# Layer-3 mixture of experts: from nine dense passes to 39 sorted tiles of 256 token rows

**Profile.** How to read it: one execution, slowest core, us unless ns; L and a number is a source line. 1 busy time by engine, 2 the same in 40 slices (tenths; PEclk the granted TensorE clock), 3 DMA queues, 4 the chain that set the end, 5 groups by cost and what they waited for, 6 DMA issues and landing times. The chain is left out here.

```text
span 3550.0 us, 74091 instructions
## 1 busy us (share of the span) xinstructions
PE 3141.1 (88%) x25690; PEld 2483.1 (70%) x25690; DVE 2262.7 (64%) x4255; ACT 2179.9 (61%) x5916; POOL 580.1 (16%) x842
## 2 busy tenths in 40 slices
PE   7999985768857995999999899998899998799998
PEld 5888874746634563888888688886788886377776
DVE  5777772436653553877777577776566665377776
ACT  4777762134633443655555577776676777489997
POOL 2222213630110110100100122221222220011110
PEclk9999996888968996999999899999999999799999
DMA  8000002523204220000000000000000000000000
GB/s 154 15 0 0 0 0 45 175 87 100 72 6 117 60 59 22 18 9 9 18 1 0 7 0 0 0 0 0 1 0 0 0 0 1 0 18 12 12 6 24
DMA packets 125962, 93.39 MB, mean 26 GB/s; under 512 B 49336, under 2 KB 106880, under 8 KB 125792
## 3 DMA queue, kind: packets, MB, share of 16 engines
q1 hardware_dynamic: 119984, 73.88, 8.5%
q0 software_dynamic: 5808, 17.24, 1.5%
HBM read 64.02 MB, written 31.27 MB: 27 GB/s over the span
## 5 line engine op out<-in xcount | busy, mean ns | idle before, releaser
L1653 DVE TENSOR_TENSOR f_h_lo<-f_h,f_h_hi 128x512 fp32r<-128x512 f32 x576 | 409.2, 713 | 112.9 <-ACT f_h_hi L1608 110.9
L1507 PE MATMUL score<-f_x_hi,f_w_hi 128*128 (+1 forms) x832 | 351.4, 422 | 13.9 <-DVE f_x_lo L1626 13.9
L1509 PE MATMUL score<-f_x_lo,f_w_hi 128*128 (+1 forms) x832 | 326.8, 393 | 0.0
L1508 PE MATMUL score<-f_x_hi,f_w_lo 128*128 (+1 forms) x832 | 325.3, 391 | 0.0
L1598 ACT ACTIVATE f_silu<-score 128x512 f32<-128x512 f32 x256 | 153.3, 599 | 220.5 <-PE score L1509 220.4
L748 ACT ACTIVATE work_layer<-work_layer 128x128 f32<-128x128 f32 x512 | 199.1, 397 | 123.0 <-DVE work_layer L694 123.0
L748 ACT ACTIVATE work_attention<-work_attention 128x128 f32<-128x128 f32 x512 | 199.0, 396 | 123.2 <-DVE work_attention L694 123.2
L1075 DVE TENSOR_REDUCE work_layers<-score 128x4 f32<-128x512 f32 x256 | 165.0, 687 | 137.3 <-PE score L989 137.0
L1647 DVE TENSOR_TENSOR f_h<-score,f_silu 128x512 f32<-128x512 f32 x256 | 176.4, 689 | 112.5 <-PE score L1509 110.5
L748 ACT ACTIVATE work_attention<-score,work_attention 128x128 f32<-128x128 f32 x512 | 183.3, 387 | 98.3 <-DVE work_attention L694 98.3
L675 DVE COPY work_attention<-bank 128x512 f32<-128x512 f32 x128 | 88.5, 691 | 233.7 <-PE bank L597 233.7
(11 more groups left out here) (389 smaller groups left out, 7978.6 us busy)
## 6 DMA issues: line engine op xcount, KB each, us to landing
qk_rows<-work_layers SPq DMA_DIRECT2D x16, 512.0 KB, 4.6
work_layers<-qk_rows SPq DMA_DIRECT2D x128, 64.0 KB
o_rows<-work_layers SPq DMA_DIRECT2D x128, 64.0 KB
work_layers<-o_rows SPq DMA_DIRECT2D x32, 256.0 KB, 3.4
raw_experts<-in_L_ffn_We SPq DMA_DIRECT2D x16, 256.0 KB, 2.9
work_layers<-token_rows SPq DMA_DIRECT2D x23, 129.0 KB, 2.5
token_rows<-expert_rows SPq DMA_DIRECT2D x23, 128.0 KB, 5.4
work_layer<-in_x SPq DMA_DIRECT2D x8, 256.0 KB, 3.3
```

What stands on the lines that cost most here:

```text
L1507: pe.matmul(bank, wh[:, at:at + P], hi, start=first, stop=False)
L1508: pe.matmul(bank, wl[:, at:at + P], hi, start=False, stop=False)
L1509: return pe.matmul(bank, wh[:, at:at + P], lo, start=False, stop=last)
L1653: dve.tensor_tensor(slot(hl, j), slot(h, j % NH), slot(hh, j).bitcast(F32), ALU.subtract).then_inc(lo_ready, 1)
```

**Starting point.**

| what | value |
|---|---|
| time, median of 3 | 3554.29 us (3549.61 to 3556.1) |
| the profiled execution's own time | 3552.01 us |
| its span in the profile | 3550.0 us |
| TensorE matmul busy | 3141.1 us (88%), 25690 instructions |
| VectorE busy | 2262.7 us (64%) |
| ScalarE busy | 2179.9 us (61%) |
| GpSimd busy | 580.1 us (16%) |
| DMA | 93.39 MB, mean 26 GB/s |

**Computes.**

```python
E, K, I, C = 8, 2, 512, 128
xf = x.reshape(-1, C)                        # 4096 tokens
logits = relu(xf @ Wr1 + br1) @ Wr2 + br2
gates = softmax(logits, axis=-1)
tg, ti = top_k(gates, K)
tg = softmax(tg / K, axis=-1)
out = silu(xf @ Ws1 + bs1) @ Ws2 + bs2       # shared expert
for e in range(E):
    h = silu(xf @ We1[e] + be1[e]) @ We2[e] + be2[e]
    w = sum(tg * (ti == e), axis=-1)         # zero for 6 of the 8 experts
    out = out + w[:, None] * h
x = x + tanh(g_ffn[3]) * out
```

**Change tried.** The layer-3 route, the dense feed-forward and the store become one function, `sparse_top2`. It computes the same picks, sorts the 8,192 pairs of token and pick by expert into 39 tiles of 256 rows, and scatters every token row twice to DRAM (64 indirect transfers), each with its own place in the result and its weight in two more columns. While the scatters run, TensorE, ScalarE and VectorE compute the shared expert and the biases be2 for all tokens in float32 and turn x back to token rows. Then 39 tiles run: weights are gathered by an indirect transfer, the rows are turned, the two products follow in float32, the result is multiplied by the weight of its row and is scattered to its place. At the end both results of every token are read back, added to x and stored. The expert weights are copied to DRAM rows beside the second attention of layer 3, and the tiles in DRAM are zeroed beside the attention of layer 0. In the plan of layer 0 the places of unused rows of layer 3 are written too, and the token ids are copied by 8 instructions instead of 32. The diff, cut to its core:

```diff
+            sp.wait_ge(k.sp3_zero_in, 16 * nt3)
+            sp.wait_ge(spare_ready, 2)
+            sp.dma_start(k.sp3_x_d[:, P:P + 1].rearrange("(n p) o -> p (n o)", n=nt3 * SH), spare3,
+                         allow_slow_non_contiguous=True).then_inc(k.sp3_spare_in, 16)
...
-            for b in range(B):
-                dve.tensor_copy(stage[b // TPG][:, b % TPG * R + P:(b % TPG + 1) * R], ids[:, b:b + 1]).then_inc(ids_ready, 1)
+            step(dve.tensor_scalar(spare3, iota[:, 0:nt3 * SH], float(P), None, ALU.mult))
+            dve.tensor_scalar(spare3, spare3, part, float(2 * T), ALU.add, ALU.add).then_inc(spare_ready, 1)
+            for g in range(G):
+                dve.tensor_copy(stage[g].rearrange("p (i c) -> p i c", i=TPG)[:, :, P],
+                                ids[:, TPG * g:TPG * (g + 1)]).then_inc(ids_ready, 1)
...
+def sparse_top2(nc, k, name, nt, d, out):
...
+    NW, NX, NY, NM = 5, 5, 4, 8
+    W, R, MAXT = 2 * J * P + J, ROW2, T // TS
...
+    sums = [[stage[m][g][:, 0:GT] for g in range(G)] for m in range(2)]
+    SHB, SYB = [k.bank[i] for i in (1, 2, 5, 6)], [k.bank[i] for i in (7, 3)]
+    X, Y = k.bank[0], SYB
...
+    with nc.Block() as block:
+        @block.gpsimd
+        def _(pool):
+            def fetch(t):
+                if t >= NW:
+                    pool.wait_ge(y_done, t - NW + 1)
+                pool.indirect_dma_start(wt[t % NW], None, k.sp3_w_d[:, :],
+                                        bass.IndirectOffsetOnAxis(expert_i[:, t:t + 1], 0)).then_inc(w_in[t % NW], 16)
+            def send(t):
+                pool.wait_ge(y_ready, t + 1)
+                for s in range(SH):
+                    pool.indirect_dma_start(k.sp3_y_d[:, :], bass.IndirectOffsetOnAxis(home[t % NM][:, s:s + 1], 0),
+                                            ys[t % NY][:, s * P:(s + 1) * P], None).then_inc(y_out[t % NY], 16)
...
+            pool.wait_ge(k.sp3_w_in, k.sp3_w_n)
+            pool.wait_ge(k.sp3_spare_in, 16)
+            pool.wait_ge(marks_ready, 4 * G)
+            pool.wait_ge(places_ready, 1)
+            for b in range(B):
+                g, i = b // TPG, b % TPG
+                if i == 0:
+                    pool.wait_ge(staged, 2 * (g + 1))
+                for m in range(2):
+                    pool.indirect_dma_start(k.sp3_x_d[:, :], bass.IndirectOffsetOnAxis(slot_i[m][:, b:b + 1], 0),
+                                            stage[m][g][:, i * R:(i + 1) * R], None).then_inc(scattered, 16)
+            for t in range(nt + 3):
+                if t < nt:
+                    fetch(t)
+                if t >= 3:
+                    send(t - 3)
+        @block.sync
+        def _(sp):
+            sp.dma_start(be2, d["L3_ffn_be2"]).then_inc(be2_in, 16)
+            sp.wait_ge(scattered, 16 * 2 * B)
+            for t in range(nt):
+                if t >= NX:
+                    sp.wait_ge(y_ready, t - NX + 1)
+                sp.dma_start(xs[t % NX].rearrange("p (s r) -> p s r", s=SH),
+                             k.sp3_x_d[t * TS:(t + 1) * TS, :].rearrange("(s p) d -> p s d", s=SH)).then_inc(x_in[t % NX], 16)
+            for i in range(NY):
+                sp.wait_ge(y_out[i], 16 * SH * len(range(i, nt, NY)))
+            for g in range(G):
+                for m in range(2):
+                    at = m * T + g * GT
+                    sp.dma_start(sums[m][g].rearrange("p (i d) -> p i d", i=TPG),
+                                 k.sp3_y_d[at:at + GT, :].rearrange("(i p) d -> p i d", i=TPG)).then_inc(rows_in[g], 16)
+        @block.tensor
+        def _(pe):
...
+            def shared_first(g):
+                for j in range(J):
+                    if g >= 1:
+                        pe.wait_ge(sh_ready, J * (g - 1) + j + 1)
+                    pe.matmul(SHB[j], ws1[:, j * P:(j + 1) * P], tokens(k.xn_t, g * GT, GT),
+                              start=True, stop=True).then_inc(sh_done, 1)
+            def shared_second(g):
+                if g >= 2:
+                    pe.wait_ge(res_ready, g - 1)
+                for j in range(J):
+                    pe.wait_ge(sh_ready, J * g + j + 1)
+                    ins = pe.matmul(SYB[g % 2], ws2[:, j * P:(j + 1) * P], sh[g % 2][:, j, :], start=j == 0, stop=j == J - 1)
+                ins.then_inc(sy_done, 1)
+            def turn(t):
+                pe.wait_ge(x_in[t % NX], 16 * (t // NX + 1))
+                if t >= 1:
+                    pe.wait_ge(x_ready, t)
+                for s in range(SH):
+                    ins = pe.transpose(X[:, s * P:(s + 1) * P], xs[t % NX][:, s * R:s * R + P], k.ident[:, :])
+                ins.then_inc(tr_done, 1)
+            def first(t):
+                pe.wait_ge(w_in[t % NW], 16 * (t // NW + 1))
+                pe.wait_ge(x_ready, t + 1)
+                for j in range(J):
+                    if t >= 1:
+                        pe.wait_ge(h_ready, J * (t - 1) + j + 1)
+                    pe.matmul(SHB[j][:, 0:TS], wt[t % NW][:, j * P:(j + 1) * P], xt[t % 2], start=True, stop=True).then_inc(h_done, 1)
+            def second(t):
+                if t >= 2:
+                    pe.wait_ge(y_ready, t - 1)
+                pe.wait_ge(h_ready, J * (t + 1))
+                for s in range(SH):
+                    for j in range(J):
+                        ins = pe.matmul(Y[t % 2][:, s * P:(s + 1) * P], ht[t % 2][:, j, s * P:(s + 1) * P],
+                                        wt[t % NW][:, (J + j) * P:(J + j + 1) * P], start=j == 0, stop=j == J - 1)
+                ins.then_inc(y_done, 1)
...
+            for g in range(G):
+                if g >= 2:
+                    pe.wait_ge(staged, 2 * (g - 1))
+                for i in range(TPG):
+                    at = g * GT + i * P
+                    ins = pe.transpose(k.bank[3 + g % 2][:, i * P:(i + 1) * P], k.xn_t[:, at:at + P], k.ident[:, :])
+                ins.then_inc(turned, 1)
+                if g == 1:
+                    pe.wait_ge(hot_ready, 1)
+                    pe.matmul(k.bank[0][:, 0:B * E], upper, flat(hot), start=True, stop=True)
+                    pe.matmul(k.bank[7][:, 0:B * E], k.mean[:, :], flat(hot), start=True, stop=True).then_inc(counted, 1)
+            pe.wait_ge(staged, 2 * G)
+            pe.wait_ge(tot_read, 1)
+            shared_first(0)
+            for g in range(G):
+                if g + 1 < G:
+                    shared_first(g + 1)
+                shared_second(g)
...
+            for g in range(G):
+                pe.wait_ge(gates_copied, g + 1)
+                if g >= 2:
+                    pe.wait_ge(be2_added, g - 1)
+                pe.matmul(k.bank[1 + g % 2], be2, tokens(gates_t, g * GT, GT), start=True, stop=True).then_inc(be2_done, 1)
...
+            turn(0)
+            for t in range(nt):
+                first(t)
+                if t + 1 < nt:
+                    turn(t + 1)
+                if t >= 1:
+                    second(t - 1)
+            second(nt - 1)
...
+        @block.scalar
+        def _(act):
...
+            for g in range(G):
+                act.wait_ge(turned, g + 1)
+                for m in range(2):
+                    act.activation(stage[m][g].rearrange("p (i c) -> p i c", i=TPG)[:, :, 0:P],
+                                   k.bank[3 + g % 2].rearrange("p (i c) -> p i c", i=TPG), ACT.Copy).then_inc(staged, 1)
+            act.wait_ge(small, k_bs2)
+            for g in range(G + 1):
+                for j in range(J):
+                    if g < G:
+                        act.wait_ge(sh_done, J * g + j + 1)
+                        if g >= 2:
+                            act.wait_ge(sy_done, g - 1)
+                        act.activation(sh[g % 2][:, j, :], SHB[j], ACT.Silu, bias=k.b1_3[:, j:j + 1]).then_inc(sh_ready, 1)
+                if g >= 1:
+                    act.wait_ge(sy_done, g)
+                    if g >= 3:
+                        act.wait_ge(added, g - 2)
+                    act.activation(res[(g - 1) % 2], SYB[(g - 1) % 2], ACT.Identity, bias=gbs2, scale=gate).then_inc(res_ready, 1)
+            for g in range(G):
+                act.wait_ge(out_turned, g + 1)
+                act.activation(tokens(k.xn_t, g * GT, GT), k.bank[(0, 4)[g % 2]], ACT.Copy).then_inc(out_copied, 1)
+            for t in range(nt):
+                if t >= 2:
+                    act.wait_ge(y_done, t - 1)
+                for j in range(J):
+                    act.wait_ge(h_done, J * t + j + 1)
+                    act.activation(ht[t % 2][:, j, :], SHB[j][:, 0:TS], ACT.Silu,
+                                   bias=wt[t % NW][:, 2 * J * P + j:2 * J * P + j + 1]).then_inc(h_ready, 1)
+            o_h = out.rearrange("b s d -> s b d")
+            for g in range(G):
+                act.wait_ge(summed, 2 * (g + 1))
+                act.dma_start(o_h[:, TPG * g:TPG * (g + 1), :], sums[0][g].rearrange("p (b d) -> p b d", b=TPG)).then_inc(stored, 16)
+            act.wait_ge(stored, 16 * G)
+        @block.vector
```

(73 more changed lines are left out.)

204 lines of the change are left out of this document (added).

**Effect.** Faster: a run takes 4.1% less time than it did.

The kernel after takes 3408.86 us, median of 4 (3405.92 to 3413.3), against 3555.13 us of the kernel before on the same chip: a ratio of 0.9593, 95% interval 0.9576 to 0.9609, so 146 us less. Measured again, beside other runs of before (3558.9 us), the ratio was 0.9579 (0.9563 to 0.9595). The profiled execution has a span of 3404.2 us, against 3550.0.

A forecast was written before the change was run, and what follows sets the result against it. The dense layer-3 stretch was taken as bounded by matmul and activation volume; an in-order chain of picks, plan, scatters, fill, tiles and tail replaces it, ending near 3393, 157 us before 3550: 3554 - 157 + 2 = 3399 us, range 3372 to 3430.

The forecast's parts named there:

- the dense stretch: Layer-3 feed-forward, all 9 experts over all tokens, TensorE busy 410.49 of 415 us: claimed to be removed by the change.
- the picks of the experts in front of it: Layer 3, before the new stage: claimed to stay where they are, ending at about 3104 us.
- the extra zeros and ids in layer 0: Longer fill of spare ids and zeros in layer 0: claimed to lie beside other work, charged 2 us.
- The plan: Layer 3 after the picks, marks and two slots with larger ownership tables: 15 us, to 3119, against 9.2 in layer 0.
- 64 scatters: Token rows scattered after the plan, at layer 0's spacing of 1.27 us: 81 us, to 3200.
- TensorE's work beside them: Shared expert in float32, 55 us of TensorE, with gates and turning back some 75 us, hidden beside the scatters.
- the pace of the tiles: 39 tiles of layer 3 at layer 0's 3.94 us each: 154 us, to 3362, last send landing near 3368.
- The tail: After the last send lands, reading 16 blocks of 256 KB, adding and storing: another 25 us, ending near 3393.
- start: Start of the new layer-3 chain, at the end of the picks: 3103.28 + 0.43, about 3104 us.
- fill: Filling the pipe between the scatters and the steady run of the tiles: about 8 us.
- The rival: Layer-3 tiles don't overlap, about 8.3 us each: 324 us instead of 154, kernel about 3569 us; slower given 0.03.

**Why the prediction was right, and which terms were off.**

The main cause of the measured 146 us is the arithmetic left out. In the dense stage before, TensorE multiplied 9 x 4,096 rows and was busy 410 of 415 us; after, it multiplies 4,096 rows for the shared expert and 39 x 256 = 9,984 for the tiles, 14,080 instead of 36,864. That it isn't the plainer product was shown by keeping all rows and making each product one float32 matmul: 3653.0 us, 96 us slower than before, with a product of 512 columns every 0.86 us where the three matmuls on parts took 3 x 0.23 = 0.69 us (1,789 records in the dense window of 415 us). How much of it is kept depends on overlap: with TensorE made to wait with the shared expert until all scatters had landed, the kernel took 3485.28 us, which is 76 us more than after the change and still 72 us (2.0%) less than before. The Trainium skill (FP8 and Floating Point Precision, section TensorE Precision Notes) says that true FP32 takes four passes through the array; the trace agrees, 0.86 us against 0.23 us for one matmul on parts, a ratio of 3.7.

The prediction added up one chain of stages to 3399 us, and the kernel took 3408.86. Point by point:

- **It was right that the dense stretch goes and that the picks of the experts in front of it stay.** They end at 3105.0 us where they ended at 3103.7. Whether the extra zeros and ids in layer 0, charged with 2 us, cost anything isn't shown: a point just behind the picks lies between 3101.7 and 3109.5 us in the traces of the kernel after and its variants, which are all alike up to there.
- **It was right that the scatters are the term beside which the shared expert hides.** The plan (each pair's place in the tiles): forecast 15 us, measured 17.0 (3105.0 to 3122.0). 64 scatters: forecast 81 us, measured 81.5. TensorE's work beside them (shared expert, be2, turning back): forecast 75 us, measured 81.8. What the prediction left unsaid is how little slack there is: this side work ended at 3196.7 us, the scattered rows landed at 3204.8, and the first tile's rows were back in SBUF for TensorE at 3208.9, so it stood idle for 12.1 us. With half of the scatters the tiles began only 11 us earlier, not 40.
- **The step that was mis-sized is the pace of the tiles.** It was read from layer 0 as 3.94 us per tile, which with the last send to be landed gave 160 us; from the tiles' first product to the last send the kernel took 167.9 us, at 4.11 us per tile. The prediction named TensorE and GpSimd as close behind each other, but neither sets the pace: TensorE needs 3.73 us for a tile (products at 3218.50 and again at 3222.24), GpSimd's three issues 3.83. A loop does: weight gather to landing 4.7 us, first products, second products of the tile before, weighting, two sends, next gather, 12.2 us for three tiles. With the gather issued one tile earlier the pace fell to 3.75 us and the kernel took 3394.39 us, beside 3407.58 unchanged on the same chip. That the forecast came so near owes something to the way it was made: layer 0 issues its gathers with the same lead of three tiles, and its 3.94 us were already above TensorE's 3.73 (products at 645.04 and at 648.77 in the trace before), so the price of a loop may well have been in the number without being named. That the same loop paces layer 0 is not shown, and why the pace is 0.17 us per tile slower here was not isolated.
- **The tail was right.** 25 us forecast, 26.2 measured from the last send to the end: 16 blocks read in 12.3 us of issue, the last landing 7.2 us after, at a DMA share of 0.85 and 245 GB/s. No matmul runs there, only VectorE's additions (11.08 us busy) and the stores.

The misses along the chain add up: 1.0 (start) + 2.0 (plan) + 0.5 (scatters) - 1.4 (fill) + 7.9 (tiles) + 1.2 (tail) = 11.2 us, which takes the forecast end of 3393 to 3404.2, the measured span. The 2 us charged for layer 0 take up part of it: 9.2 us are left, beside the 9.9 by which the median misses 3399. All but one of the terms came out longer than forecast. The rival, tiles that don't overlap at all at some 8.3 us each, did not come: the gathers were issued three tiles ahead. Its price was too low as well: gather, products, weighting, sends and next issue in series are the 12.2 us of the loop.

**What to carry to other kernels.**

When a dense stage becomes sorted tiles, price the whole chain and not only the arithmetic: of the 299 us that stand in the place of 446 (from the end of the picks to the end), the tiles are 168, and planning, scattering, filling and reading back are the rest. Lay work that needs no sorting beside the scatters, and compare both ends: shortening one gains only until the other ends last (40 us less of scatters brought 11 here). In a ring of buffers look at which instruction an issue stands behind: a prefetch queued after the sends of an earlier tile ties the pace to the whole loop, though every engine in it has time to spare. One more tile of lead was worth 14 us here, and the next limit was then TensorE's own 3.73 us.

**What the runs showed of the hardware that was not expected.**

- An indirect transfer of GpSimd shows as 0.96 to 0.98 us with 0.30 us of issue between two, whether it moves 66 KB of rows or 526 KB of weights (an estimate from the shapes in the diff), but the weights land 4.4 us (median) after the issue, and up to 6.36 us in the chain. The Trainium skill (Perfetto Trace Analysis, section DMA Instruction — SWDGE (GPSIMD)) says that the profile's end of such an instruction is the end of writing the descriptors, not of moving the data; the trace agrees, 0.98 us for the instruction of a weight gather against 4.4 to its landing.
- TensorE began the first tile at the lower of its two clock levels: the granted clock was 0.50 (1.2 GHz) from 3204 to 3212 us and 1.00 (2.4 GHz) from 3214 to 3219. The first tile's products at 3210.12 took until the next tile's at 3214.70, 4.6 us; in the kernel with half of the scatters, at 1.00, the same took 2.7 us (3203.15 to 3205.89). The lower level cost about 2 us here. The 12 us without a matmul ahead of it aren't shown to be the reason: with the shared expert moved behind the scatters TensorE was idle for only 0.69 and 0.61 us there, and its first tile took 4.4 us, at 0.57 from 3290 to 3294. In the kernel after the clock also stood at 0.50 from 3180 to 3193, with TensorE busy for all 13 us.

```profile
3289.38 0.44 PE L2239 MATMUL score<-ident,work_layer 128*128 128x128 f32 x2 [0.69 <-ACT xn_t L2352]
3290.43 2.02 PE L2248 MATMUL score<-attn_weights 128*128 128x256 f32 x4 [0.61 <-DVE attn_weights L2482]
...
3294.86 1.10 PE L2248 MATMUL score<-attn_weights 128*128 128x256 f32 x4 [0.56 <-issue]
```

- TensorE's side work and 64 scatters issued 1.28 us apart did not slow each other: the scatters took 80.5 us beside the shared expert and 79.7 without it, the side work 81.8 and 82.8.
